# Attention: row maxima from full-array matmuls in units of 512 keys, with three PSUM banks for scores and for maxima

**Profile.** One profiled execution on the slowest core, in us unless ns is written; L12 is line 12 of the kernel. 1 busy time (PEld: TensorE's weight loads), 2 busy tenths in 40 slices (PEclk: granted clock), 3 DMA queues, 4 the chain that ended last, 5 costly groups with the idle time before them and its releaser, 6 DMA issues. The chain is left out here.

```text
span 5296.9 us, 82808 instructions
## 1 busy us (share of the span) xinstructions
PE 4559.5 (86%) x25792; PEld 2900.2 (55%) x25792; DVE 3727.4 (70%) x4809; ACT 2326.3 (44%) x3747; POOL 2562.3 (48%) x1341
## 2 busy tenths in 40 slices
PE   6689999968888588888888888888885775999999
PEld 6678888846666322222222222222223664888888
DVE  6667777667787677777777777777763886777776
ACT  4433333322232155555555555555553443333332
POOL 2334444345665355555555555555554554344443
PEclk9999999979999799999999999999997887999999
DMA  4465555344444633433333334433323654555552
GB/s 134 140 199 174 172 176 169 107 146 151 147 146 136 155 67 88 88 88 84 81 81 86 88 86 88 88 87 81 81 63 105 189 161 124 183 172 177 171 175 90
DMA packets 450425, 664.71 MB, mean 125 GB/s; under 512 B 190336, under 2 KB 191616, under 8 KB 450240
## 3 DMA queue, kind: packets, MB, share of 16 engines
q1 hardware_dynamic: 409280, 596.01, 40.8%
q0 software_dynamic: 40960, 66.65, 4.0%
HBM read 502.77 MB, written 178.33 MB: 129 GB/s over the span
## 5 line engine op out<-in xcount | busy, mean ns | idle before, releaser
L1474 POOL TENSOR_TENSOR att_pairsum<-att_p,att_p 128x1024 f32<-128x1024 f32 x512 | 1204.7, 2375 | 1029.0 <-ACT att_p L1492 550.8
L1547 DVE TENSOR_REDUCE att_big<-att_mx 128x2 f32<-128x2048 f32 x512 | 1174.3, 2293 | 625.5 <-PE att_mx L1601 617.1
L1492 ACT ACTIVATE att_p<-att_st 128x512 f32<-128x512 f32 x2048 | 1141.0, 598 | 914.6 <-PE att_st L1623 840.7
L1623 PE MATMUL att_st<-att_q,att_k 128*128 128x512 f32 x2048 | 907.1, 486 | 89.6 <-ACT att_p L1492 72.4
L1623 PEld LDWEIGHTS att_st<-att_q,att_k 128*128 128x128 f32 x2048 | 351.8, 191 | 810.9 <-ACT att_p L1492 538.3
L1633 PE MATMUL att_op<-att_p,att_v 128*32 128x512 f32 x4096 | 600.9, 661 | 1.6 <-ACT att_p L1492 1.0
L845 DVE TENSOR_TENSOR e_w<-e_raw,e_w 128x2048 fp32r<-128x2048 f32 x192 | 439.4, 2290 | 9.8 <-ACT e_w L840 5.8
L863 ACT ACTIVATE e_sg<-e_gp 128x324 f32<-128x324 f32 x256 | 113.3, 443 | 632.2 <-PE e_up L176 617.3
L840 ACT ACTIVATE e_w<-e_raw 128x2048 fp32r<-128x2048 f32 x192 | 366.4, 1909 | 55.6 <-DMA e_raw<-in_w_gate 47.9
L1601 PE MATMUL att_mx<-att_mk,att_mq 32*128 32x512 f32 x2048 | 264.9, 505 | 124.1 <-DVE att_big L1547 104.5
L899 DVE SCALAR_TENSOR_TENSOR e_xg<-e_yp,e_meta,e_xg 108x512 f32<-108x512 f32 x192 | 144.2, 751 | 314.7 <-PE e_yp L176 314.7
(11 more groups left out here) (146 smaller groups left out, 9013.2 us busy)
## 6 DMA issues: line engine op xcount, KB each, us to landing
e_raw<-in_w_gate SPq DMA_DIRECT2D x64, 1024.0 KB, 5.7
e_raw<-in_w_up SPq DMA_DIRECT2D x64, 1024.0 KB, 9.5
e_raw<-in_w_down SPq DMA_DIRECT2D x64, 1024.0 KB
att_q<-q SPq DMA_DIRECT2D x192, 256.0 KB, 4.1
att_k<-k SPq DMA_DIRECT2D x192, 256.0 KB, 6.2
att_mq<-q SPq DMA_DIRECT2D x128, 256.0 KB, 7.7
r_x<-in_x SPq DMA_DIRECT2D x16, 1024.0 KB
x<-r_base SPq DMA_DIRECT2D x16, 1024.0 KB, 9.7
```

The lines of the kernel that those rows point to most:

```text
L1474: nc.gpsimd.tensor_tensor(out=pairsum[h][g % 2][:, :], in0=pr[h][2 * g % RING][:, :], in1=pr[h][(2 * g + 1) % RING][:, :], op=ALU.add).the ...
L1492: nc.scalar.activation(pr[h][kt % RING][:, c * HALF:(c + 1) * HALF], st[c][:, :], ACT.Exp, scale=SCALE).then_inc(s_exp, 1)
L1547: nc.vector.tensor_reduce(out=big[:, :, qt], in_=mx[:, :, :, :].rearrange("p h c k -> p h (c k)"), axis=AX.X, op=ALU.max).then_inc(s_max, 1)
L1623: nc.tensor.matmul(st[c][:, :], kst[b][:, h, kt * P:(kt + 1) * P], qst[b][:, h, c * HALF:(c + 1) * HALF], start=True, stop=True).then_inc( ...
```

**Old kernel.**

| what | value |
|---|---|
| median of 3 runs | 5297.65 us (5293.94 to 5299.45) |
| profiled execution, its time / its span | 5298.74 us / 5296.9 us |
| busy in the span: PE, DVE, ACT, POOL | 4559.5, 3727.4, 2326.3, 2562.3 us |
| attention, 2400 to 2800 us: PE, DVE, ACT, POOL busy | 352.19, 285.87, 231.38, 219.32 of 400 us |
| granted TensorE clock in that stretch | 0.95 of full speed |
| reductions of `mx` (128 x 2048) in 2400 to 3400 us | 234 of 2293 ns each; eight a pair, so 34.2 us a pair |
| score matmuls in the whole program | 2048, 32 a pair, so 64 pairs |

**Reference program.**

```python
scores = jnp.einsum('bqhd,bkhd->bhqk', q, k) / np.sqrt(hd).astype(np.float32)
attn = jax.nn.softmax(scores, axis=-1)
out = jnp.einsum('bhqk,bkhd->bqhd', attn, v).reshape(B, L, D)
```

**Patch.** Seven things change together. The maximum of a query tile is now computed from the high and low parts in 96 rows of the array, in four matmuls (one for each head and half of the keys), each into one of three banks with its own reduction to `halves`. The scores have three banks instead of two. A small reduction (`join`) takes the maximum of the two halves into `big`, which is now fp32, 32 columns wide (one filled) and double; the split into two bf16 parts is gone, and `row` multiplies `big` by the fp32 identity. The loads of `mq` and `mk` are gone. In a step, the order on TensorE is now one score, then maxima and scores in turn. The row and the sums move: the row stands before the products of step 4, the sums stand in steps 0, 2, 6 and 7 (before: 0, 2, 5 and 6). ScalarE's copies stand one exponential earlier, and those of the row are spread over two steps.

```diff
     CH = 4 * KT
+    NM = CH + 1
     NG2 = KT // 2
+    NB = 3
...
+    TOTALS = {KT - 2: 0, KT - 1: 1, 0: 2, 2: 3}
...
-        mq = [sb(f"mq{b}", [P, L], F32R) for b in range(DEPTH)]
-        mk = [sb(f"mk{b}", [P, HALF], F32R) for b in range(DEPTH)]
-        big = sb("big", [P, 2, KT])
-        parts = sb("parts", [P, 2, KT, HD], BF16)
+        halves = sb("halves", [P, 2, KT, 2])
+        big = S.pair(sb, "big", [P, 2, KT, HD])
-        st = S.pair(ps, "st", [P, HALF])
-        mx = ps("mx", [P, 2, 2, HALF])
+        st = [ps(f"st{n}", [P, HALF]) for n in range(NB)]
+        mx = [ps(f"mx{n}", [P, HALF]) for n in range(NB)]
...
+        def prior(n):
+            return n - NB if n >= NB else max(m for m in range(CH) if m % NB == n) - CH
...
-                        if last and (kt, x) == (0, 2):
+                        if last and (kt, x) == (0, 1):
                             copy_o(*last)
-                        if last and (kt, x) == (2, 2):
+                        if last and (kt, x) == (2, 1):
                             copy_z(*last)
-                        if left and (kt, x) == (ROW, 2):
-                            copy_row(*ahead(i, b, 1))
+                        if left and kt in (ROW, ROW + 1) and x == 1:
+                            copy_row(*ahead(i, b, 1), kt - ROW)
...
             def maxima(i, b, qt):
                 p = DEPTH * i + b
-                dve.wait_ge(s_mx, KT * p + qt + 1)
                 if qt == 0:
-                    dve.wait_ge(s_mlo, p)
-                nc.vector.tensor_reduce(out=big[:, :, qt], in_=mx[:, :, :, :].rearrange("p h c k -> p h (c k)"),
-                                        axis=AX.X, op=ALU.max).then_inc(s_max, 1)
-
-            def split(i, b):
+                    dve.wait_ge(s_max, NM * p)
+                for h in range(2):
+                    for c in range(2):
+                        n = 4 * qt + 2 * h + c
+                        dve.wait_ge(s_mx, CH * p + n + 1)
+                        nc.vector.tensor_reduce(out=halves[:, h, qt, c:c + 1], in_=mx[n % NB][:, :], axis=AX.X,
+                                                op=ALU.max).then_inc(s_max, 1)
+
+            def join(i, b):
                 p = DEPTH * i + b
-                dve.wait_ge(s_max, KT * (p + 1))
-                dve.wait_ge(s_row, p)
-                nc.vector.tensor_tensor(out=parts[:, :, :, 0], in0=big[:, :, :], in1=big[:, :, :],
-                                        op=ALU.max).then_inc(s_mhi, 1)
-                dve.wait_ge(s_mhi, p + 1)
-                nc.vector.tensor_tensor(out=parts[:, :, :, 1], in0=big[:, :, :], in1=parts[:, :, :, 0],
-                                        op=ALU.subtract).then_inc(s_mlo, 1)
+                dve.wait_ge(s_max, NM * (p + 1) - 1)
+                dve.wait_ge(s_row, past(p - 1))
+                nc.vector.tensor_reduce(out=big[b % 2][:, :, :, 0], in_=halves[:, :, :, :], axis=AX.X,
+                                        op=ALU.max).then_inc(s_max, 1)
...
-                pe.wait_ge(s_max, KT * p + qt)
-                for c in range(2):
-                    for h in range(2):
-                        rows = slice((2 * c + h) * HD, (2 * c + h + 1) * HD)
-                        last = nc.tensor.matmul(mx[:, h, c, :], mq[b][rows, qt * P:(qt + 1) * P], mk[b][rows, :],
-                                                start=True, stop=True)
-                last.then_inc(s_mx, 1)
+                pe.wait_ge(s_max, past(NM * p + prior(n) + (1 if n >= NB else 0)))
+                nc.tensor.matmul(mx[n % NB][:, :], qst[b][0:3 * HD, h, qt * P:(qt + 1) * P],
+                                 kst[b][0:3 * HD, h, half(c)], start=True, stop=True).then_inc(s_mx, 1)
...
-                            last = nc.tensor.matmul(zp[tile(h, c), t * P:(t + 1) * P], parts[:, h, c * (KT // 2) + t, :],
-                                                    identb[:, :], start=True, stop=True)
+                            last = nc.tensor.matmul(zp[tile(h, c), t * P:(t + 1) * P], big[b % 2][:, h, c * (KT // 2) + t, :],
+                                                    ident[:, :], start=True, stop=True)
...
-                pe.wait_ge(s_exp, past(CH * p + 4 * kt + x - 1))
-                nc.tensor.matmul(st[c][:, :], kst[b][:, h, kt * P:(kt + 1) * P],
+                pe.wait_ge(s_exp, past(CH * p + prior(4 * kt + x) + 1))
+                nc.tensor.matmul(st[(4 * kt + x) % NB][:, :], kst[b][:, h, kt * P:(kt + 1) * P],
                                  qst[b][:, h, c * HALF:(c + 1) * HALF], start=True, stop=True).then_inc(s_st, 1)
...
                 for kt in range(KT):
+                    if kt == 2 and before:
+                        totals(p - 1, TOTALS[kt], left)
+                    if kt == ROW and left:
+                        row(*nxt)
                     if kt > 0:
                         products(p, b, kt - 1)
                     elif before:
                         products(p - 1, (b - 1) % DEPTH, KT - 1)
-                    if kt in (0, 2) and before:
-                        totals(p - 1, 2 + kt // 2, left)
-                    if kt == ROW and left:
-                        row(*nxt)
-                    if kt in (ROW + 1, ROW + 2):
-                        totals(p, kt - ROW - 1, left)
-                    for x in (2, 3):
-                        scores(p, b, kt, x)
-                    if kt < TURN and left:
-                        rough(*nxt, FIRST + kt)
-                    if kt >= TURN and left >= 2:
-                        rough(*ahead(i, b, 2), kt - TURN)
-                    for x in (0, 1):
-                        if kt + 1 < KT:
-                            scores(p, b, kt + 1, x)
-                        elif left:
-                            scores(p + 1, nxt[1], 0, x)
+                    if kt == 0 and before:
+                        totals(p - 1, TOTALS[kt], left)
+                    if kt >= KT - 2:
+                        totals(p, TOTALS[kt], left) 
+                    scores(p, b, kt, 3)
+                    for x in range(4):
+                        if kt < TURN and left:
+                            rough(*nxt, 4 * (FIRST + kt) + x)
+                        if kt >= TURN and left >= 2:
+                            rough(*ahead(i, b, 2), 4 * (kt - TURN) + x)
+                        if x > 0 and kt + 1 < KT:
+                            scores(p, b, kt + 1, x - 1)
+                        elif x > 0 and left:
+                            scores(p + 1, nxt[1], 0, x - 1)
```

More of the change, by code:

```diff
@@ L1354, in attention @@
     FIRST = KT - TURN
+    TOTALS = {KT - 2: 0, KT - 1: 1, 0: 2, 2: 3}
     with S.ctx:
         ident = sb("ident", [P, P])
-        identb = sb("identb", [P, P], BF16)
         ones = sb("ones", [P, HD])
@@ L1376, in attention @@
         s_memset = sem("s_memset")
-        s_identb = sem("s_identb")
         s_in = [sem(f"s_in{b}") for b in range(DEPTH)]
@@ L1380, in attention @@
         s_max = sem("s_max")
-        s_mhi = sem("s_mhi")
-        s_mlo = sem("s_mlo")
         s_row = sem("s_row")
@@ L1395, in attention @@
         N_OUT = 4
-        N_IN = 3 + 3 + 2 + 2 + 1
+        N_IN = 3 + 3 + 1
         def tile(h, c):
             return slice((2 * h + c) * HD, (2 * h + c + 1) * HD)
+        def prior(n):
+            return n - NB if n >= NB else max(m for m in range(CH) if m % NB == n) - CH
         def half(c):
@@ L1425, in load @@
                                  k_in[part, src[0], :].rearrange("(h d) q -> d h q", h=2)).then_inc(s_in[b], 16)
-                for c in range(2):
-                    rows = slice(2 * c * HD, 2 * (c + 1) * HD)
-                    sp.dma_start(mq[b][rows, :].bitcast(F32), q_in[0, src[0], :]).then_inc(s_in[b], 16)
-                    sp.dma_start(mk[b][rows, :].bitcast(F32), k_in[0, src[0], half(c)]).then_inc(s_in[b], 16)
                 sp.wait_ge(s_v, past(KT * (p - DEPTH + 1)))
@@ L1462, in _ @@
         def _(pool):
-            nc.gpsimd.memset(parts[:, :, :, :], 0.0).then_inc(s_memset, 1)
+            for par in range(2):
+                nc.gpsimd.memset(big[par][:, :, :, :], 0.0).then_inc(s_memset, 1)
             nc.gpsimd.memset(ones[:, :], 1.0).then_inc(s_memset, 1)
-            pool.wait_ge(s_memset, 2)
+            pool.wait_ge(s_memset, 3)
             for b in range(DEPTH):
@@ L1491, in exps, with copy_row @@
                 act.wait_ge(s_st, CH * p + 4 * kt + x + 1)
-                nc.scalar.activation(pr[h][kt % RING][:, c * HALF:(c + 1) * HALF], st[c][:, :], ACT.Exp,
+                nc.scalar.activation(pr[h][kt % RING][:, half(c)], st[(4 * kt + x) % NB][:, :], ACT.Exp,
                                      scale=SCALE).then_inc(s_exp, 1)
-            def copy_row(i, b):
+            def copy_row(i, b, c):
                 act.wait_ge(s_row, DEPTH * i + b + 1)
-                for c in range(2):
-                    nc.scalar.activation(qst[b][3 * HD:4 * HD, 1, half(c)], zp[tile(1, c), :],
```

(94 more changed lines are left out.)

**Predicted.** TensorE was taken as the bound, busy 88% of the stage. Plain steps unchanged, the row's 4.8 us a pair less about 1.1 for fp32 gave 3.7 net, times 64 pairs 237 us: 5060 us, range 4990 to 5165.

**Effect.** Faster: a run takes 4.1% less time than it did.

The changed kernel takes 5081.36 us (median of 4 runs, 5071.56 to 5086.59) against 5296.24 us; the ratio is 0.9592, 95% interval 0.9573 to 0.961. Of the 222.5 us between the two profiled spans, 210.1 lie in attention: from its first instruction to the end of its last copy it takes 2033.1 us (1776.0 to 3809.1) instead of 2243.2 (1786.9 to 4030.1).

A forecast was written before the change was run, and what follows sets the result against it.

The forecast's parts named there:

- The gain lies at the row: Step with the row: the split's waits, TensorE's idling and slow products and sums cost 4.8 us a pair; net gain 3.7.
- the fp32 row: Row's transpose in fp32 instead of bf16: should cost about 1.1 us, where bf16 took 0.41 us.
- The step with the row: Step holding the row in the kernel before: 6.66 us, 3.56 more than a plain one, counted as the row's cost.
- a plain step stays at 3.1 us: Step between product groups: 1.00 us of products, 7 x 0.23 and 0.50 for the last matmul, 3.1 us as before.
- Maxima and scores follow each other at 0.23 us: TensorE in a plain step: each further full-array matmul of 512 columns costs about 0.23 us of pipeline.
- the feared drain: Other side, TensorE between 96-row maxima and 128-row scores: 0.50 us a matmul, 1.9 us more a step, about 6030 us; slower 0.12.
- VectorE's reductions follow each other every 0.60 us: VectorE in a plain step: four quarter reductions of about 0.6 us each fit in the step.
- Half-width units let TensorE go on: At the row: half-width units were to let TensorE continue, part of the net 3.7 us a pair.
- the waits for exponentials: Plain step: waits caused by two score banks go away, helping make the extra columns nearly free; no separate time given.

**Why the prediction was right, and where its steps were not.**

The main cause is the split of the maxima into two bf16 parts. In the kernel before, two VectorE instructions of 16 elements a partition lasted about 2.3 us each beside GpSimd's additions and 0.23 us each when GpSimd was idle; TensorE waited for them once a pair and then worked for a while at 1.2 instead of 2.4 GHz (granted clock 0.50 from 2616.6 to 2618.6 us, behind idle gaps of 1.50 and 1.28 us). With the split taken away and a row of one bf16 part, in the old structure (tiles of 2048 columns, two score banks, the old order), the kernel fell from 5291 to 5100 us, and it fell to 5104 us when the split stayed and only GpSimd's additions were cut to an eighth. Put back into the changed kernel, it brought the time to 5245 us.

The Trainium skill, page "SBUF — State Buffer", section "Who interferes with whom", says of this that a VectorE instruction with two SBUF inputs contends with a GpSimd instruction that reads SBUF. The trace agrees: both inputs of the split lie in SBUF, and it lasts 2.3 us beside additions of 2.4 us and 0.23 us without them.

Point by point, against 5060 us forecast and 5081 measured:

- "The gain lies at the row", where the maxima are split and turned: right. The forecast put it at 4.8 us a pair less 1.1 for the fp32 row (0.89 measured, from start to start), 3.7 net, 237 us. Unsplit alone, in the old structure, a plain pair of heads (one without a return of TensorE's loop) fell from 34.04 us to 31.50 with the fp32 row and to 30.84 with a bf16 one, so this term was too large: 2.5 us with the row that was forecast. The step with the row kept a wait of 1.34 us for an exponential, which the sum had counted to the row. That the split's two instructions were waiting for GpSimd the forecast did not say; it priced their time as it stood.
- That a plain step stays at 3.1 us: nearly. Maxima and scores follow each other at 0.23 us where nothing waits, as forecast, and the feared drain between 96-row and 128-row matmuls does not occur. But the step takes 3.19 us: VectorE's reductions follow each other every 0.60 us, as put in, yet each lasts 684 ns, and the fourth maximum waits 0.28 us for the bank of the first. Over 512 steps the 0.09 us are 46 us.
- "Half-width units let TensorE go on" while VectorE is held up: wrong. With the split in the new structure TensorE waited 2.95 us for a maximum bank and a plain pair took 33.63 us.
- The new structure (units of 512 keys, three banks, the new order) was given no gain of its own: a term that was missed. With a one-part bf16 row in both, it is worth 103 us (5100 to 4998), and 94 of that is lost again when two score banks replace the three. The forecast named the waits for exponentials and put no time on them.
- The length of TensorE's loop, which holds four pairs, was missed too. The fp32 row and the waits of the small units bring the loop from 1624 to 1846 instructions; at each return its branch then lasts 4.5 us in the median instead of 0.2, and TensorE works at a granted clock of 0.50 behind it. The instruction queue moves 3.13 MB instead of 1.06. With a bf16 row, 128 instructions fewer, the branch is back at 0.2 us and the kernel takes 4998 us: this term costs 83 us, nearly all of it at the returns. Only kernels with the fp32 row had such long loops, so no run shows the length apart from that row; what speaks for it is that the packets come through every turn in those kernels and in no other.

On this the Trainium skill, page "Runtime: NRT & Kernel Launch", section "Instruction fetch mechanics", says that instructions are fetched in blocks of 16 KiB into a small memory, and that a taken branch whose target is not held there forces a fetch before execution can go on. The packets (3.13 MB in 191, so 16 KiB each) and the long branch agree. The section gives TensorE room for 2048 instructions; by the count in the traces here a loop of 1751 was already fetched again, one of 1719 was not, and the measurement decides.

So the total came out close partly by luck. Along the runs it is 5291 less 191 for the split, less 103 for the structure, plus 83 for the fp32 row with its longer loop, 5080 us. The forecast took 237 us for the split and the fp32 row together, and nothing for the structure and the longer loop, which nearly cancelled.

**What to carry to other kernels.**

A tiny instruction that lasts microseconds may be waiting, not working: compare its duration with one from a stretch where its neighbour is idle, as 0.23 against 2.3 us here, before pricing its removal. Give TensorE one more score bank than ScalarE's steady rate needs if a loop return or a copy can hold ScalarE up for a step: the third bank was worth 94 us here. Before lengthening a loop body, count the instructions of one turn and look at the branch's duration and the instruction queue's packets: here a loop of 1719 instructions returned in 0.2 us and one of 1751 in 3.5.

**What the hardware showed unexpectedly.**

- A branch of TensorE's loop went from 0.2 us to 3.5 us (1751 instructions a turn) and 4.5 us (1846), with no step between 1623 and 1719. The exact limit between 1719 and 1751 was not tried, nor whether it depends on where the loop starts, nor a longer loop without the fp32 row.
- ScalarE pays for its return in every kernel here, though its loop holds 378 instructions a turn: the first instruction behind the branch comes 2.3 to 2.7 us after it. With three score banks and the bf16 row TensorE's matmuls did not wait for it; with two banks they waited 2.0 us.
- In the loop the first instruction of the split ends about 0.1 us after the addition of GpSimd that was under way when it began (2607.82 + 2.30 = 2610.12 us; two additions of 4.70 us in all from 2607.64, so the first ends near 2610.0).
- The fp32 transposes of the row cost 0.89 us from start to start where they stand (2609.88 to 2610.77), but only 0.14 us of a plain pair: against the kernel with the bf16 row the rest was taken up by TensorE's wait for VectorE right behind it, 0.42 us in that kernel's trace.
